# A macaron layer (mixture of experts, linear attention, mixture of experts) on eight cores: order of the attention stage, number of its residual buffers, and pieces of the shared down weights

**Profile.** One profiled execution on the slowest core, in us unless ns is written; L12 is line 12 of the kernel. 1 busy time (PEld: TensorE's weight loads), 2 busy tenths in 40 slices (PEclk: granted clock), 3 DMA queues, 4 the chain that ended last, 5 costly groups with the idle time before them and its releaser, 6 DMA issues.

```text
span 2006.7 us, 26061 instructions; the slowest of 8 cores (1970.3 to 2006.7 us)
## 1 busy us (share of the span) xinstructions
PE 1621.4 (81%) x8642; PEld 761.4 (38%) x8642; DVE 689.0 (34%) x1049; ACT 458.6 (23%) x672; POOL 604.3 (30%) x645
## 2 busy tenths in 40 slices
PE   4779989889692549999876764789999998937797
PEld 2434444434241224444322322344444444413333
DVE  4452222212120125676644443622222222201345
ACT  1212222223120113222362230122222222212000
POOL 2223334334241113333322112233334443422121
PEclk9889999889896679999988787999999999967899
DMA  9828778885999974333332215665959978998687
GB/s 228 174 62 152 144 146 169 163 172 122 178 182 189 186 217 159 144 126 137 87 82 89 72 60 146 148 100 106 209 107 188 202 163 168 213 179 185 191 250 261
DMA packets 100111, 313.79 MB, mean 156 GB/s; under 512 B 37392, under 2 KB 37392, under 8 KB 86928
## 3 DMA queue, kind: packets, MB, share of 16 engines
q0 software_dynamic: 64848, 193.11, 52.4%
q1 hardware_dynamic: 35136, 119.03, 16.6%
HBM read 777.59 MB, written 83.89 MB: 429 GB/s over the span
## 4 chain that ended last, share of the span: by engine, by line
PE 48%; DMA 30%; DVE 8%; issue 7%; POOL 3%; ACT 2%; another core or an unknown queue 2%; DVEq 0%; SPq 0%; POOLq 0%; ACTq 0%
DMA xg<-xn_d,tok 14%; PE pb L322 9%; PE pb L317 9%; PE pb L367 7%; PE pb L351 6%; PE pb L345 6%; DMA yg<-y_d,posi 5%; DMA out<-xin 4%; DMA x1r<-x_d 3%; DMA wgt<-WgA,idx 2%; PE pb L417 2%; PE pb L333 2%; PE pb L479 1%; PE pb L529 1%
## 5 line engine op out<-in xcount | busy, mean ns | idle before, releaser
L322 PE MATMUL pb<-xnT,ss 128*128 128x512 bf16 x1024 | 247.7, 386 | 25.1 <-DVE hsh L778 25.1
L317 PE MATMUL pb<-xnT,ss 128*128 128x512 bf16 x1024 | 252.2, 391 | 6.5 <-DMA ss<-Ss_d 6.5
L417 PE MATMUL pb<-wsd,hsh 128*128 128x512 bf16 x1024 | 230.6, 386 | 17.0 <-DVE xin L968 16.0
L351 PE MATMUL pb<-wup,xgT 128*128 128x512 bf16 x768 | 189.6, 392 | 27.3 <-DMA wup<-WuA,idx 27.3
L778 DVE TENSOR_TENSOR hsh<-ssg,pb 128x512 bf16<-128x512 bf16 x128 | 88.0, 688 | 341.1 <-PE pb L322 317.4
L367 PE MATMUL pb<-wdn,hT 128*128 128x512 bf16 x768 | 201.4, 409 | 0.0
L345 PE MATMUL pb<-wgt,xgT 128*128 128x512 bf16 x768 | 184.9, 384 | 15.4 <-DMA wgt<-WgA,idx 12.2
L1157 POOL DMA_INDIRECT wgt<-WgA,idx x94 | 93.1, 991 | 324.3 <-PE pb L345 302.1
L926 DVE TENSOR_TENSOR ht<-sg,pb 128x512 bf16<-128x512 bf16 x96 | 66.1, 688 | 322.9 <-PE pb L351 305.8
L1157 POOL DMA_INDIRECT wdn<-WdA,idx x94 | 93.0, 989 | 257.3 <-PE pb L367 254.3
L659 ACT ACTIVATE xgT<-pb 128x1024 bf16<-128x1024 bf16 x96 | 98.2, 1023 | 310.4 <-PE pb L333 308.8
(11 more groups left out here) (166 smaller groups left out, 1756.6 us busy)
## 6 DMA issues: line engine op xcount, KB each, us to landing
y_d<-ysb SPq DMA_DIRECT2D x96, 512.0 KB
xin<-x_in SPq DMA_DIRECT2D x32, 512.0 KB, 6.2
ss<-Ss_d POOLq DMA_DIRECT2D x32, 512.0 KB, 10.7
xn_d<-xn_tok SPq DMA_DIRECT2D x32, 256.0 KB, 6.2
wsd<-Wsd_d POOLq DMA_DIRECT2D x2, 4096.0 KB, 37.3
x_d<-xin SPq DMA_DIRECT2D x16, 512.0 KB, 2.6
x1r<-x_d SPq DMA_DIRECT2D x16, 512.0 KB, 4.7
x_d<-x1r SPq DMA_DIRECT2D x16, 512.0 KB, 5.0
```

What stands on the lines that cost most here:

```text
L317: m = e.matmul(pb[6][:, :], ss[j % 4][:, ch(kc)], xnT[:, kc, t * 512:(t + 1) * 512], start=(kc == 0), stop=(kc == KC - 1))
L322: m = e.matmul(pb[7][:, :], ss[j % 4][:, ch(8 + kc)], xnT[:, kc, t * 512:(t + 1) * 512], start=(kc == 0), stop=(kc == KC - 1))
L351: m = e.matmul(pb[1][:, :], xgT[:, kc, :], half(wup[l], kc), start=(kc == 0), stop=(kc == KC - 1))
L417: m = e.matmul(pb[b + n][:, :], hsh[:, hc, ch(c)], wsd[:, hc * 1024 + n * 512:hc * 1024 + n * 512 + 512], start=(hc == 0), stop=(hc == 15))
```

**Timings so far.**

| | us |
|---|---|
| median of 3 runs | 1998.4 (1995.46 to 2001.93) |
| the profiled execution | 2008.38 |
| its span, the slowest core (number 7) | 2006.7 |
| spans of the other cores | 1970.3 to 2003.1 |
| TensorE busy, matmul | 1621.4 (81%) |
| VectorE busy | 689.0 (34%) |
| GpSimd busy | 604.3 (30%) |
| ScalarE busy | 458.6 (23%) |

**Reference program.**

```python
x = L0_attn_x                                   # (8, 2048, 1024), float32
x = x + 0.5 * ffn(layernorm(x))
x = x + attn(layernorm(x))
x = x + 0.5 * ffn(layernorm(x))                 # the same weights again

def ffn(xt):                                    # 16 experts of 512, top 2; shared part of 2048
    gates = softmax(xt @ Wg.T)
    scores, inds = top_k(gates, 2); scores /= sum(scores)
    y = sum over the two experts of scores * ((silu(xt @ We_gate[e]) * (xt @ We_up[e])) @ We_down[e])
    shared = silu(xt @ Ws_gate.T) * (xt @ Ws_up.T) @ Ws_down.T
    return y + sigmoid(xt @ Wsg.T) * shared

def attn(x):                                    # 16 heads of 64, linear attention
    Q, K = elu(x @ Wq.T + bq) + 1, elu(x @ Wk.T + bk) + 1
    V = x @ Wv.T + bv
    KV = einsum('bshd,bshe->bhde', K, V)
    Z = 1 / (einsum('bshd,bhd->bsh', Q, K.sum(1)) + 1e-6)
    return einsum('bshd,bhde,bsh->bshe', Q, KV, Z).reshape(b, s, E) @ Wo.T + bo
```

**Patch.**

- Keys and values: the shared down product of chunks 1 and 2 now stands before the first transpose, and that of chunk c+3 behind the keys and values of chunk c (before: c+1, ahead of them). Its banks are 6, 0, 4 and then 4 in the first ffn, and 6, 0, 4 in turn in the second. The transpose of chunk c+1 comes behind the values of c, and kv(c) at the end of the same turn. On VectorE and GpSimd the combine, the statistics and the gathers run further ahead to match.
- Queries and output: the rows of reciprocals alternate between banks 7 and 6; the denominator is taken behind the output quarter, not within the query quarter (but for the last). Six residual buffers in place of three; the statistics of a residual's first half follow that half at once; the storing of the normed chunk and the next load stand one chunk later in SyncE's order.
- ffn: the shared down weights are fetched in four pieces, one a slot, in place of one transfer; the key weights come behind all slots. In the routing, two of VectorE's shared products (hsh) stand earlier: one before posi, one behind rowA.

```diff
@@ -102,7 +102,8 @@
     Qf = [at(f"Qf{i}", W3 + 8192 * i, [128, KC, 512], BF16) for i in range(2)]
-    x1r = [at(f"x1r{i}", W3 + 32768 + 4096 * i, [128, D]) for i in range(3)]
+    x1r = [at(f"x1r{i}", off, [128, D]) for i, off in
+           enumerate((W3 + 32768, W3 + 36864, W3 + 40960, W3 + 69632, WK + 12288, WK))]
     Mw = at("Mw", W3 + 49152, [128, KC, D], BF16)
...
@@ -252,6 +253,10 @@
         LNF = (0, 2)
+
+        def sd_bank(f, c):
+
+            return (6, 0, 4)[min(c, 2) if f == 0 else c % 3]
 
@@ -399,19 +404,19 @@
 
-            def sd_bank(f, c):
-                return 6 if (c == 0 or (f == 1 and c % 2 == 0)) else 4
-
             def sh_down(f, c):
...
                 if c == 0:
-                    e.wait_ge(d_wsd, 16 * (f + 1))
+                    e.wait_ge(d_wsd, 64 * (f + 1))
                     e.wait_ge(s_hs, 64 * (f + 1))
                 elif c == 1:
+                    e.wait_ge(s_sl, NSLOT * (f + 1))
+                    e.wait_ge(s_h, NSLOT * (f + 1))
+                elif c == 2:
                     e.wait_ge(s_y0, NSLOT * (f + 1))
...
                 else:
-                    e.wait_ge(s_x1, 2 * c if f == 0 else 32 + 2 * (c - 1))
+                    e.wait_ge(s_x1, 2 * c if f == 0 else 32 + 2 * (c - 2))
                 for n in range(2):
@@ -423,8 +428,7 @@
                     e.wait_ge(d_wk, 16)
-                    e.wait_ge(s_sl, NSLOT)
-                    e.wait_ge(s_h, NSLOT)
+                    e.wait_ge(s_x1, 4)
                 for n in range(2):
@@ -456,15 +460,17 @@
             def keys_values():
+                sh_down(0, 1)
+                sh_down(0, 2)
+                xt(1, 0)
                 for c in range(NCH):
-                    xt(1, c)
-                    if c + 1 < NCH:
-                        sh_down(0, c + 1)
                     keys(c)
                     values(c)
-                    if c:
-                        kv(c - 1)
-                kv(NCH - 1)
+                    if c + 1 < NCH:
+                        xt(1, c + 1)
+                    if c + 3 < NCH:
+                        sh_down(0, c + 3)
+                    kv(c)
 
@@ -501,7 +507,7 @@
                 e.wait_ge(s_ksm, 2)
-                wait(e, s_da, t)
+                wait(e, s_qz, 8 * t)
                 for kc in range(KC):
@@ -510,11 +516,13 @@
                 e.wait_ge(s_rbf, t + 1)
-                wait(e, s_qz, r)
+                wait(e, s_qz, r - 1)
                 if r == 0:
...
                     e.wait_ge(s_vv, 32)
-                e.matmul(pb[7][:, :], esel[:, ch(k)], rbf[:, :], start=True, stop=True).then_inc(s_r, 1)
+                if k == 1:
+                    e.wait_ge(s_da, t + 1)
+                e.matmul(pb[7 - k % 2][:, :], esel[:, ch(k)], rbf[:, :], start=True, stop=True).then_inc(s_r, 1)
 
...
@@ -542,7 +550,11 @@
                 lg(1, 4 * t + 1)
-                after()
+                if t < 2:
+                    denom(t + 1)
+                else:
+                    recip_rows(3, 6)
+                    recip_rows(3, 7)
 
@@ -558,15 +570,9 @@
                 recip_rows(t - 1, 6)
-                denom(t)
                 recip_rows(t - 1, 7)
-
-            def nothing():
-                pass
-
-            def last_rows():
-                recip_rows(3, 6)
-                recip_rows(3, 7)
+                if t == 3:
+                    denom(3)
 
@@ -587,11 +593,11 @@
             query_quarter(1)
-            out_quarter(0, nothing)
+            out_quarter(0)
             query_quarter(2)
-            out_quarter(1, nothing)
+            out_quarter(1)
             query_quarter(3)
-            out_quarter(2, last_rows)
+            out_quarter(2)
             for cc in range(4):
@@ -740,11 +746,14 @@
                 i = n * 16 + c
-                if c == 0 and n:
-                    e.wait_ge(s_nx, n * 16)
-                    e.wait_ge(s_ve, n * 16)
+                if n == 1:
+                    if c == 0:
+                        e.wait_ge(s_nx, 16)
+                        e.wait_ge(s_ve, 16)
+                    e.wait_ge(s_x1, 2 * c + 2)
                 wait(e, s_mv, i - 1)
-                e.bn_stats(st[c % 2][:, 0, :], half(src, 0)).then_inc(s_bn, 1)
+                if n < 2:
+                    e.bn_stats(st[c % 2][:, 0, :], half(src, 0)).then_inc(s_bn, 1)
                 e.bn_stats(st[c % 2][:, 1, :], half(src, 1)).then_inc(s_bn, 1)
...
@@ -863,6 +874,7 @@
                 e.wait_ge(s_rt, b + 26)
+                s_mul(f, S_ROUTE[f] + 2)
                 e.tensor_copy(posi[:, :], posf[:, :]).then_inc(s_rt, 1)
@@ -882,7 +894,7 @@
                                 op=ALU.is_equal).then_inc(s_rt, 1)
-                s_mul(f, S_ROUTE[f] + 2)
+                s_mul(f, S_ROUTE[f] + 3)
 
@@ -907,7 +919,6 @@
                 e.tensor_copy(idx[:, :], eb[:, :]).then_inc(s_rt, 1)
-                s_mul(f, S_ROUTE[f] + 3)
                 e.wait_ge(s_tk, f + 1)
@@ -961,15 +972,12 @@
             def combine_shared(f, c):
-                bank = 6 if (c == 0 or (f == 1 and c % 2 == 0)) else 4
+                bank = sd_bank(f, c)
                 e.wait_ge(s_xb, f * 16 + c + 1)
...
                                            half(xin[c % 3], n), op0=ALU.mult, op1=ALU.add).then_inc(s_x1, 1)
-                if f == 0:
-                    e.wait_ge(s_x1, 2 * c + 2)
-                    stats(1, c, xin[c % 3])
 
@@ -995,19 +1003,25 @@
                 combine_shared(0, 0)
+                stats(1, 0, xin[0])
+                combine_routed(0, 1)
                 norm(1, 0, xin[0])
-                combine_routed(0, 1)
+                combine_shared(0, 1)
+                stats(1, 1, xin[1])
+                combine_routed(0, 2)
                 for c in range(NCH):
-                    if c + 1 < NCH:
-                        combine_shared(0, c + 1)
+                    if c + 2 < NCH:
+                        combine_shared(0, c + 2)
                     key_bias(c, 0)
...
                     if c + 2 < NCH:
-                        combine_routed(0, c + 2)
+                        stats(1, c + 2, xin[(c + 2) % 3])
                     value_bias(c, 0)
                     value_bias(c, 1)
+                    if c + 3 < NCH:
+                        combine_routed(0, c + 3)
                     key_sum(c, 0)
@@ -1037,29 +1051,36 @@
                     e.wait_ge(s_den, t + 1)
-                e.tensor_tensor(Qf[t % 2][:, k, :], Qf[t % 2][:, k, :], pb[7][:, :], op=ALU.mult).then_inc(s_qz, 1)
+                e.tensor_tensor(Qf[t % 2][:, k, :], Qf[t % 2][:, k, :], pb[7 - k % 2][:, :],
+                                op=ALU.mult).then_inc(s_qz, 1)
 
...
                 e.wait_ge(s_xo, c + 1)
-                e.tensor_tensor(half(x1r[c % 3], n), pb[4 + n][:, :], half(x1r[c % 3], n),
+                e.tensor_tensor(half(x1r[c % 6], n), pb[4 + n][:, :], half(x1r[c % 6], n),
                                 op=ALU.add).then_inc(s_x2, 1)
-                if n == 1:
-                    e.wait_ge(s_x2, 2 * c + 2)
-                    stats(2, c, x1r[c % 3])
+                e.wait_ge(s_x2, 2 * c + n + 1)
+                if n == 0:
+                    if c == 0:
+                        e.wait_ge(s_nx, 32)
+                        e.wait_ge(s_ve, 32)
+                    e.wait_ge(s_mv, 32 + c - 1)
+                    e.bn_stats(st[c % 2][:, 0, :], half(x1r[c % 6], 0)).then_inc(s_bn, 1)
+                else:
+                    stats(2, c, x1r[c % 6])
 
...
                     if cc:
-                        norm(2, c - 1, x1r[(c - 1) % 3])
+                        norm(2, c - 1, x1r[(c - 1) % 6])
                     if t == 2 and cc >= 1:
...
                         q_scale(3, 2 * cc - 1)
-                norm(2, 4 * t + 3, x1r[(4 * t + 3) % 3])
+                norm(2, 4 * t + 3, x1r[(4 * t + 3) % 6])
 
@@ -1068,7 +1089,8 @@
                 q_scale(t - 1, 7)
-                recip(t)
+                if t == 3:
+                    recip(3)
 
...
@@ -1247,12 +1271,14 @@
                         ss_after(f, s_first(f, p - 1), s_first(f, p))
-                    if s_first(f, p) == 64 and not sent:
-                        sent = True
-                        e.wait_ge(s_su, 64 * (f + 1))
-                        e.dma_start(wsd[:, :], Wsd_d[:, :]).then_inc(d_wsd, 16)
-                        if f == 0:
-                            e.dma_start(wk.rearrange("p k o -> p (k o)"), Wk_d[:, :]).then_inc(d_wk, 16)
+                    if s_first(f, p) == 64 and sent < 4:
+                        if sent == 0:
+                            e.wait_ge(s_su, 64 * (f + 1))
+                        q = slice(sent * 4096, sent * 4096 + 4096)
+                        e.dma_start(wsd[:, q], Wsd_d[:, q]).then_inc(d_wsd, 16)
+                        sent += 1
+                if f == 0:
+                    e.dma_start(wk.rearrange("p k o -> p (k o)"), Wk_d[:, :]).then_inc(d_wk, 16)
 
@@ -1315,13 +1341,17 @@
 
+            gather(0, 3)
```

(65 more changed lines are left out.)

**Estimate beforehand.** In attention TensorE was taken to wait on order and buffers, not its own speed. Terms 50 + 20 + 5 + 10 = 85 us took 1998.4 to 1913 us; predicted 1915 us, between 1880 and 1950.

**Effect.** Run time went down by 2.7%.

The kernel takes 1942.38 us (median of 4 runs, 1941.68 to 1954.43) in place of 1999.27 us (median of 4 runs of the kernel before, one more than the table before the prediction had). The ratio over all runs is 0.9727, with a 95% interval of 0.969 to 0.9763; the two medians alone give 0.9715. The predicted 1915 us was 27 us too low; the range of 1880 to 1950 us holds the time.

The account below looks back on a forecast made before the run.

Parts of the forecast that it names:

- 50 from queries and output: Queries and output projection: two banks and six residual buffers remove two thirds of 71 us idle, plus some clock gain: 50 us.
- 20 from keys and values: Keys and values: 13.8 us of products fill a wait, twelve waits (11.8 us) mostly vanish, about 5 us return: net 20.
- 5 from the routing: Routing: a shared up product of 3.57 us leaves the path to the row list, twice: 5 us.
- 10 from the fetching of weights: Both ffn passes: shared down weights in pieces and later key weights shorten a 48.06 us gate weight wait: 10 us net.
- one of the two that it named first: Queries and output: two banks and six buffers were named to attack the 45.0 us and 41.5 us waits.
- The reading of the waits: Queries and output: 45.0 us from one shared bank and VectorE behind a late residual; most of 41.5 us from GpSimd.
- 41.5 us for the normed chunk: Queries and output: waits for xn_tok, mostly from GpSimd holding back the next rstd while three residual buffers are reloaded.
- two thirds of the idle time go, and a little more at the higher clock: Queries and output: of TensorE's 71 us idle two thirds go, and with the higher clock the gain is 50 us.
- Two of the predicted terms: Keys and values: shared down products of 6.92 us each move into the wait; twelve other waits, 11.8 us, mostly vanish.
- 5 us that were expected to come back at its end: End of keys and values: about 5 us return because no shared down product is left to cover the key map.
- the wait itself would stay 27.4 us and be filled: Start of keys and values: two shared down products, 13.8 us, move into the 27.4 us wait for first gather and norm.
- the queue of key weights, value weights and gathers: Start of attention: these queue up while residual reloads still pace the output, eating all gains: 2005 us; slower given 0.02.

**Why the prediction was right, and its sum too large.**

The prediction said faster, by 85 us: 50 from queries and output, 20 from keys and values, 5 from the routing, 10 from the fetching of weights. The kernel went from 1999 to 1942 us, 57 us. The main cause is one of the two that it named first: the residual buffers. With three of them put back alone (and SyncE's order of loads that goes with three) the kernel took 1984.5 us, a ratio to the kernel before of 0.9897 against the changed kernel's 0.9727, and the stretch from the first query to the last output projection grew from 217.7 to 252.9 us, of 259.0 before.

**Queries and output: 50 predicted, 41.3 measured** (mean of six cores, the two that ran at a lower clock left out; 49.0 on core 7, from which the prediction was read). The reading of the waits was right in kind. With three buffers GpSimd waited for a reload ahead of adding the bias, the reciprocal deviation of the last chunk stood behind that in its order, and the norm, TensorE's transposes and VectorE's scaling behind that. These waits of GpSimd went from 94.6 to 17.4 us on core 7, and back to 95.6 with three buffers put back. Of the 41.5 us for the normed chunk that the prediction counted, only 27.3 lay in this stretch, and 6.2 are left of them. The second bank for the rows of reciprocals is a real gain too: with one bank put back alone the stretch took 233.4 us, 15.7 more.

The step that was mis-sized is "two thirds of the idle time go, and a little more at the higher clock". On core 7 idle time fell from 86.3 to 51.0 us, 41%, and the higher clock gave 12.7 us. Three things keep the idle time up, and the prediction had none of them. First, one residual is still late. Its reload took 14.07 us to land, where the median of all loads and stores of residuals is 4.3 us, and the old chain stood again: GpSimd waited 6.62 us for it, VectorE's norm 5.21 us for GpSimd, and the output projection 8.68 us for the Qf that VectorE scales behind the norm. Changed kernel, core 7:

```profile
1168.51 2.34 POOL L1382 TENSOR_TENSOR x1r<-x1r,bob 128x1024 f32<-128x1024 f32 x1 [6.62 <-DMA x1r<-x_d]
1171.86 2.75 DVE L775 TENSOR_SCALAR xn_tok<-x1r,mv,rs 128x1024 bf16<-128x1024 f32 x1 [5.21 <-POOL rs L1167]
1174.53 1.27 DVE L1054 TENSOR_TENSOR Qf<-Qf,pb 128x512 bf16<-128x512 bf16 x2
1176.05 3.57 PE L537 MATMUL pb<-Mw,Qf 128*128 128x512 bf16 x8 [8.68 <-DVE Qf L1054]
```

On the eight cores this longest wait of the output projection for Qf is 7.4 to 14.1 us. GpSimd had issued two weight fetches at 1151.46 and 1152.18 us, around the time of the reload's own issue at 1154.31; that they slowed it is not shown. Second, the moved denominator puts the reciprocal on TensorE's path: two waits of 5.5 us on core 7. The late residual and these two are 19.6 of the 51.0 us. Third, GpSimd's addition of the bias now runs just as VectorE norms, and VectorE's norm, 0.81 us alone, takes 2.53 us. In time order, changed kernel, core 7, start and length:

```profile
1094.34 2.35 POOL L1382 TENSOR_TENSOR x1r<-x1r,bob 128x1024 f32<-128x1024 f32 x1
1094.71 2.53 DVE L775 TENSOR_SCALAR xn_tok<-x1r,mv,rs 128x1024 bf16<-128x1024 f32 x1
```

The norm ends 0.55 us after the addition does (1097.24 against 1096.69), while all 16 additions take 2.335 to 2.355 us. Before, the same norms took 0.81 us in the median, and with three buffers put back 0.81 us again: the late residual kept the two apart. The Trainium skill, SBUF — State Buffer, section "SBUF: two separate sides", has a pair of ports that VectorE, in a mode that uses two ports or with two inputs in SBUF, shares with GpSimd, and that whichever starts first holds for its whole instruction. The trace agrees in that the norm, which started second, took 2.53 us against 0.81, and the addition was not slowed; in which mode the norm ran no run shows.

**Keys and values: 20 predicted, about 9 measured.** Two of the predicted terms are there. Before, a turn (keys, values and one shared down product) took 15.46 us, from one transpose to the next (core 7):

```profile
815.80 0.61 PE L275 MATMUL pb<-identb,xn 128*128 128x128 bf16 x8 [1.88 <-DVE xn L766]
...
831.26 0.61 PE L275 MATMUL pb<-identb,xn 128*128 128x128 bf16 x8 [0.66 <-DVE xn L766]
```

Now it takes 14.73 to 14.74 us, which is TensorE's own work (chain of waits, core 4, changed kernel):

```profile
785.07 6.91 PE pb L422 x32
...
799.80 6.91 PE pb L422 x32
...
814.54 6.91 PE pb L422 x32
```

One more shared down product left the stretch for the wait ahead of it, and the whole stretch is 14.9 us shorter. Of the 5 us that were expected to come back at its end, 3 to 4 did, by an estimate: 6.9 us for the product and 16 turns of 0.73 us make 18.6. The step that failed is that the wait itself would stay 27.4 us and be filled. On core 7 TensorE does both products in it, and then still waits 28.7 us. From the last down product to the first norm it takes 41.7 us in place of 26.2. Of these 15.5 us, 6.8 lie ahead of the gathers (two stores in a row) and 8.7 behind their issue: the norm of chunk 0 now stands behind the combine of chunk 1 on VectorE, which needs a fourth gather, and that gather can be issued only when the first buffer is read. The stores are the price of the late key weights, not of the new order: with the old order of keys and values put back alone the long store was still there (19.35 us on core 7), and TensorE's wait was 32.3 us with neither product in it. With the norm put first alone the stretch to the first keys shrank by only 2.3 us, since the keys use bank 0 and so wait 8.7 us for the same combine to empty it. With the old order put back alone, the way from the last down product to the first query took 286.3 us in place of 277.2 (medians of the cores), so the whole reordering is worth 9 us, not 20.

**Key weights and pieces: 10 predicted, about 4 by the stages, and for another reason.** The late key weights shorten the first slots by 13.8 us (541.6 against 555.4 with them fetched early) and lengthen the way to the first keys by 9.4 us (53.3 against 43.9): 2 MB were moved from a stretch in which core 7's DMA engines were 85% busy to one in which they were 96% busy. With them early, the kernel took 1953.8 us, a ratio of 0.9744 against 0.9727, which cannot be told apart. The prediction had named the queue of key weights, value weights and gathers, and still put 10 us net. The cost is seen in the store of a slot's output, which took 19.33 us to land on core 7 while the key and value weights were in flight; with the key weights early, the store on that way took 7.98 us, and 7.32 us in the kernel before. On cores 0 to 3, 6 and 7 it was 18.5 to 20.5 us, and 5.3 to 8.0 us with the key weights early. The Trainium skill, DMA: Bandwidth & Descriptors, section "Queues, rings and completion order", says that each DMA engine takes turns between its queues; the trace agrees in so far as the store, on SyncE's queue, slowed with transfers on GpSimd's. The four pieces give nothing: in one piece, with the key weights early in both, the slots took 552.5 and 544.1 us against 555.4 and 545.8. They shorten the longest wait of TensorE for a row gather (16.6 us against 36.6, core 1) but not the stretch. That the last weights land after the same bytes either way is the likely reason; it was not measured.

**Routing: 5 predicted, nothing measured** (152.4 to 152.2 us and 67.5 to 67.4). The shared up product did leave the way to the row list, and TensorE's wait now ends at the row list's first matmul. But that wasn't the last thing to end. Changed kernel, core 7, first pass:

```profile
124.09 4.41 DVE L895 TENSOR_TENSOR rowA<-iotaR,rowf 128x4096 bf16<-128x4096 f32 x1
128.43 0.67 DVE L787 TENSOR_TENSOR hsh<-ssg,pb 128x512 bf16<-128x512 bf16 x1
128.76 2.72 PE L310 MATMUL pb<-blkB,rowA 128*128 128x96 bf16 x32 [8.70 <-DVE rowA L895]
...
132.97 0.21 DVE L923 TENSOR_SCALAR same<-pb 128x48 f32<-128x48 f32 x1
133.28 0.20 DVE L925 TENSOR_TENSOR tok<-same,pb 128x48 int32<-128x48 f32 x1
```

TensorE has the list at 131.5 us, but VectorE comes to read it at 132.97 us, behind its own small operations, and it took on a shared product ahead of posi, the integer positions of the rows (0.69 us). From the last sum of posf, the same positions as floats, to tok, the finished list, the core needs 16.8 us in place of 18.1, 1.3 us less, and the stages don't show even that.

What stays open: how much of the gain that was missing in queries and output each of the late residual, the 5.5 us waits and the 2.53 us norms cost; none was taken away by itself. What the second bank gives with three buffers, and what the moved denominators and the early statistics give at all, was not run. A bank for chunk 1 that the keys don't need was not tried.

**What to carry to other kernels.**

When a wait is to be filled by moving work into it, follow the new order of every other engine through that wait: here the filling brought one more gather and one more bank into the chain that ends it, and about half of the expected gain was lost. Buffers that decouple a reload from an engine's in-order queue were worth 35 us of this stage, the largest part of the whole gain, and one reload that is still late can bring the old chain back for 7 to 14 us. Moving a transfer out of a stretch in which the DMA engines are busy pays only the difference when the next one is busy too: 13.8 us were gained here and 9.4 lost.

**What the runs showed of the hardware that was not expected.**

An fp32 to bf16 norm of 128x1024 on VectorE takes 0.81 us alone and about 2.5 us when a GpSimd addition of two SBUF tensors (2.1 to 2.35 us) has just begun, and the profile counts all of it as busy. It moved with the order of work. Norms of keys and values (x16: min/median/max ns, first and last start), before:

```profile
L766 DVE TENSOR_SCALAR xn<-xin,mv,rs x16: 811/2476/2478, 752.1 to 985.7; 128x1024 bf16<-128x1024 f32 x16
```

Changed, where GpSimd's sum of the keys comes at another moment:

```profile
L775 DVE TENSOR_SCALAR xn<-xin,mv,rs x16: 803/804/807, 749.8 to 962.2; 128x1024 bf16<-128x1024 f32 x16
```

The collision did not go away there; it moved to the first step of the routed combine, before and changed:

```profile
L956 DVE SCALAR_TENSOR_TENSOR xin<-yg,sc,xin x14: 1267/1270/1321, 768.0 to 972.3; 128x1024 f32<-128x1024 f32 x14
L967 DVE SCALAR_TENSOR_TENSOR xin<-yg,sc,xin x14: 1277/2428/2431, 753.7 to 941.2; 128x1024 f32<-128x1024 f32 x14
```

And the norms behind the residuals, before and changed, went the other way, from 0.812 to 2.528 us in the median:

```profile
L775 DVE TENSOR_SCALAR xn_tok<-x1r,mv,rs x16: 796/2528/2765, 1043.4 to 1199.4; 128x1024 bf16<-128x1024 f32 x16
```

So in keys and values the delay left the norm, for which TensorE waited before, for an operation for which it doesn't wait, and in queries and output it came to the norm. How much time either gave or cost TensorE was not measured by itself.
